# Local attention: mask added by VectorE out of PSUM, maximum from SBUF, subtraction on GpSimd

## The chip, the cores and the metric

The kernel runs on the 8 cores of one Trainium2 chip, four to a die. Each core does one sequence of a batch of eight, with no exchange between cores. The metric is device time in microseconds (us) of the slowest core. In the profile PE is TensorE's matmuls and PEld its weight loads, DVE is VectorE, ACT is ScalarE, POOL is GpSimd and SP is SyncE. DVE and ACT read PSUM, where matmuls leave their results; in this kernel GpSimd works on SBUF alone.

## The reference

Four gated blocks of cross attention and feed-forward layers run one after the other. The last block's second part is a stack of six local attention layers, each followed by a small feed-forward layer with GELU. The change is in the scores of these six layers.

```python
DEPTH = 6; HEADS = 16; DIM_HEAD = 64; WINDOW = 32; QK_SCALE = 8.0
...
q = l2norm(q) * qs
k = l2norm(k) * ksc
...
q = q * cos * scale + rotate_half(q) * sin * scale
k = k * cos * inv + rotate_half(k) * sin * inv
...
mask = (it < jb) | (it > jb + w) | (jb == -1)
sim = jnp.einsum('bhwie,bhwje->bhwij', bq, bk2) * QK_SCALE
sim = jnp.where(mask, -jnp.finfo(sim.dtype).max, sim)
attn = jax.nn.softmax(sim, -1)
out = jnp.einsum('bhwij,bhwje->bhwie', attn, bv2)
```

Each query of a window of 32 tokens sees the keys of its own window and of the one before, masked to a band of 33 keys.

## The kernel before

The program is written engine by engine, each engine's instructions in one fixed order, with semaphores between engines. The local layers are 24 turns (`STEPS`): 6 layers, 2 blocks of 128 tokens, 2 quads of heads. Turn k computes queries and keys of its quad, their norms and rotation, and the scores; the softmax, the sums over values and the output projection of turn k-1 are interleaved with it. Even turns run `first_turn_*`, odd turns `second_turn_*`. In an odd turn from the third on, the feed-forward layer of a finished block runs as well: the layer norm (its centring matmul is L1787 on PE), the up projection (L1808), the GELUs (L1965 on ACT), the product with the other half (L2123 on DVE), the down projection (L1820), the sum into `z` (L2132), and the copies into `xs` that the next layer's queries read.

The scores of a turn come in two halves b of four groups, 128 partitions by 4 x 96 columns each. Both halves use PSUM bank 5, one after the other.

- On PE, `scores_pe` first multiplies the identity with the mask in bf16 (`bandb`, L1636), which fills the bank with 0 or a large negative number, and then adds the products of queries and keys (L1642).
- On DVE, `centre_dve` takes the maximum of each row out of PSUM (L2041, signal `lo_mx`) and writes scores minus maximum to `centred_l` in SBUF (L2043, signal `lo_sub`). The signal `lo_sub` also tells PE that bank 5 is free (`first_scores_pe`, `rest_of_scores_pe`).
- On ACT, `exp_act` waits for `lo_sub` and writes the exponential (L1846).
- DVE sums it (L2047), inverts (L2049) and normalises (L2053); PE transposes (L1650) and multiplies with the values (L1666).

GpSimd does four products or sums of 128 x 512 a turn, in this order: L2011 (queries with the sine table), L2013 (keys with the sine table), L2016 (sum of the two key terms), L2020 (queries times their inverse norm, which makes `q_rot`). After some odd turns it also prepares the next layer's tables (L2000). DVE's L2113 gives L2020 its input, and DVE's L2117 makes `k_rot`, from the inverse norm that ACT writes (L1885). The first score matmul of a turn needs both. In odd turns DVE also copies the shifted block (L2088) that the centring matmul reads, and ACT the other half of it (L1942); DVE's L2098 and L2101 scale the normed block.

## Time and profile before

| | |
|---|---|
| runs: median, lowest, highest | 931.21, 919.48, 942.94 us |
| profiled execution, its own time | 931.93 us |
| its span on the slowest core (7) | 930.1 us |
| spans of the eight cores | 908.6 to 930.1 us |
| busy on core 7, share of the span | PE 71%, DVE 67%, ACT 51%, POOL 29% |
| mean granted clock, core 0 to core 7 | 0.847, 0.845, 0.851, 0.841, 0.843, 0.845, 0.815, 0.819 |

The profile lists the instructions of every engine with start and duration, and before an instruction the idle time of its engine with the instruction that ended it. The granted clock is TensorE's, as a share of 2.4 GHz. Busy shares are averages over stages with different limits; the local layers take the last third of the span, from about 588 us on.

### The profile page before, as it was taken

How to read it: one execution, taken by the hardware profiler on the slowest of the kernel's cores; microseconds unless marked ns; L12 is line 12 of the kernel's file. 1: busy time of each engine (PE TensorE's matmuls, PEld its weight loads, DVE VectorE, ACT ScalarE, POOL GpSimd, SP SyncE). 2: the span in 40 equal slices, each digit the busy share in tenths (PEclk: the TensorE clock that was granted, in tenths of full speed). 3: DMA queues.
4: the chain of work that ended last, by engine and by line, in shares of the span. 5: the costliest groups of instructions: out<-in, count | busy, mean ns of one | idle time of the engine just before them, and what ended most of it. 6: DMA issues, size and time to landing. Idle time of an engine off the chain costs nothing.

```text
span 930.1 us, 12898 instructions; the slowest of 8 cores (908.6 to 930.1 us)
## 1 busy us (share of the span) xinstructions
PE 663.5 (71%) x4746; PEld 408.0 (44%) x4746; DVE 624.7 (67%) x1344; ACT 473.7 (51%) x807; POOL 274.1 (29%) x240
## 2 busy tenths in 40 slices
PE   5798999699600007427798654789999999898885
PEld 2454334343300004124455212466676776666664
DVE  2684537843478896987466385567767778888883
ACT  4376656312410004654687361546666567767773
POOL 0563001640400000001454041443434444444540
PEclk9799998899955557557799765788888889999997
DMA  6374000000000000000000300311403114141110
GB/s 182 105 253 157 0 0 1 0 1 0 1 26 14 11 6 1 0 1 1 0 1 2 114 1 0 135 29 33 139 23 108 57 32 146 30 135 30 36 29 6
DMA packets 13150, 42.92 MB, mean 46 GB/s; under 512 B 3880, under 2 KB 5280, under 8 KB 10912
## 3 DMA queue, kind: packets, MB, share of 16 engines
q1 hardware_dynamic: 10960, 30.55, 10.9%
q10 hardware_dynamic: 2128, 11.55, 3.8%
q8 instruction: 38, 0.62, 0.3%
q14 instruction: 24, 0.20, 0.1%
HBM read 32.01 MB, written 0.13 MB: 35 GB/s over the span
## 4 chain that ended last, share of the span: by engine, by line
PE 49%; DVE 26%; ACT 12%; issue 9%; POOL 3%; DMA 1%; POOLq 0%; ACTq 0%; DVEq 0%; SPq 0%
PE ps L1620 5%; PE ps L1642 4%; PE ps L1691 4%; PE ps L354 4%; PE ps L245 3%; DVE big L979 3%; PE ps L361 3%; PE ps L248 2%; PE ps L1701 2%; PE ps L1666 2%; POOL big L2020 2%; DVE squares L975 2%; PE ps L677 2%; PE ps L558 1%; ACT scratch L415 1%
## 5 line engine op out<-in xcount | busy, mean ns | idle before, releaser
L466 POOL TENSOR_TENSOR scratch<-scratch,small 128x1024 f32<-128x1024 f32 x32 | 60.8, 1902 | 47.2 <-DVE small L521 47.2
L887 PE MATMUL ps<-small,constants 32*128 32x16 f32 x2 | 0.6, 378 | 94.6 <-DVE squares L1016 94.6
L2282 POOL TENSOR_SCALAR x<-x,small 128x512 f32<-128x512 f32 x4 | 6.2, 1564 | 194.2 <-DVE small L2328 194.2
L1691 PE MATMUL ps<-scratch,constants 128*128 128x512 f32 x96 | 56.0, 668 | 5.3 <-ACT log_variance L1869 5.2
L2020 POOL TENSOR_TENSOR big<-scratch 128x512 f32<-128x512 f32 x24 | 35.0, 1456 | 81.5 <-DVE scratch L2113 81.3
L266 DVE TENSOR_TENSOR xn<-ps,scratch 128x512 f32<-128x512 f32 (+1 forms) x33 | 22.1, 681 | 54.3 <-ACT scratch L261 54.2
L255 ACT ACTIVATE scratch<-ps 128x512 f32<-128x512 f32 (+1 forms) x34 | 19.8, 583 | 72.6 <-PE ps L245 72.6
L1620 PE MATMUL ps<-big 128*128 128x128 f32 x384 | 54.3, 301 | 2.2 <-ACT big L1854 2.2
L2011 POOL TENSOR_TENSOR scratch<-big 128x512 f32<-128x512 f32 x24 | 30.6, 1273 | 84.8 <-issue 47.4
L1620 PEld LDWEIGHTS ps<-big 128*128 128x128 f32 x384 | 50.9, 214 | 4.9 <-issue 3.6
L521 DVE TENSOR_REDUCE small<-scratch 128x16 f32<-128x1024 f32 x32 | 39.0, 1218 | 16.2 <-ACT scratch L444 15.6
L354 PE MATMUL ps<-constants,scratch 128*128 128x128 f32 x256 | 40.1, 307 | 11.4 <-ACT scratch L415 9.5
L1642 PE MATMUL ps<-big 64*64 64x96 f32 x768 | 45.8, 264 | 0.0
L410 ACT ACTIVATE big<-ps 128x1024 f32<-128x1024 f32 x32 | 32.8, 1024 | 23.0 <-PE ps L354 22.9
L245 PE MATMUL ps<-x,constants 128*128 128x512 f32 (+1 forms) x52 | 32.1, 727 | 15.4 <-DMA constants<-constants_d 10.3
L354 PEld LDWEIGHTS ps<-constants,scratch 128*128 128x128 f32 x256 | 31.7, 156 | 25.7 <-ACT scratch L415 21.5
L887 PEld LDWEIGHTS ps<-small,constants 32*128 32x128 f32 x2 | 0.5, 304 | 95.0 <-DVE squares L1016 95.0
L1642 PEld LDWEIGHTS ps<-big 64*64 64x64 f32 x768 | 36.1, 143 | 10.4 <-issue 10.4
L2041 DVE TENSOR_REDUCE small<-ps 128x4 f32<-128x384 f32 x48 | 26.2, 546 | 20.2 <-PE ps L1642 20.1
L248 PE MATMUL ps<-scratch,constants 128*128 128x512 f32 (+1 forms) x68 | 37.9, 641 | 1.5 <-ACT scratch L255 0.9
L415 ACT ACTIVATE scratch<-scratch 128x1024 f32<-128x1024 f32 x32 | 33.6, 1049 | 9.3 <-POOL scratch L466 9.3
L1863 ACT ACTIVATE scratch<-big 128x512 f32<-128x512 f32 x24 | 15.1, 630 | 44.5 <-DVE big L2063 44.5
(361 smaller groups left out, 1913.7 us busy)
## 6 DMA issues: line engine op xcount, KB each, us to landing
big<-local_attn ACTq DMA_DIRECT2D x4, 2050.0 KB, 10.6
big<-fside SPq DMA_DIRECT2D x8, 1024.0 KB, 7.2
xn<-y SPq DMA_DIRECT2D x24, 192.0 KB, 2.6
big<-local_attn SPq DMA_DIRECT2D x2, 2050.0 KB, 10.3
big<-y SPq DMA_DIRECT2D x24, 128.0 KB, 2.5
weights<-weights_d SPq DMA_DIRECT2D x1, 2164.0 KB, 14.0
big<-local_ffn ACTq DMA_DIRECT2D x4, 537.5 KB, 3.7
constants<-constants_d SPq DMA_DIRECT2D x1, 1296.5 KB, 13.9
```

The costliest lines, as they stand in the source:

```text
L245: nc.tensor.matmul(bank(c)[:, 0:w], C("centre"), part(src, c, w), start=True, stop=True).then_inc(sem("ln_centred"), 1)
L248: nc.tensor.matmul(bank(n + c - 1)[:, 0:w], C("mean"), part(sc2, c - 1, w), start=True, stop=True)\
L354: ins = nc.tensor.transpose(bank(TURN_BANK + a // 4)[:, a % 4 * P:(a % 4 + 1) * P], prob[j % 3][:, a * P:(a + 1) * P], ident)
L410: nc.scalar.activation(probT[b % 2][:, :, t, :], bank(TURN_BANK, 2).rearrange("p (a q) -> p a q", a=H // 2), ACT.Copy)\
L415: nc.scalar.activation(prob[j % 3], prob[j % 3], ACT.Exp).then_inc(sem("at_exp"), 1)
L466: nc.gpsimd.tensor_tensor(by_head(prob[j % 3]), by_head(prob[j % 3]), per_head(mx[j % 2]), ALU.subtract)\
L521: nc.vector.tensor_reduce(mx[j % 2].rearrange("p (r h) -> p r h", r=4), by_head(prob[j % 3]), AX.X, ALU.max)\
L1620: ins = nc.tensor.matmul(out[:, h * BT:(h + 1) * BT], LA(l, name)[:, at:at + P], xs[l % 2][:, WIN + blk * BT:WIN + (blk + 1) * BT], start= ...
L1642: ins = nc.tensor.matmul(bank(5)[rows, g * GK:(g + 1) * GK], q_rot[k % 2][rows, at:at + GQ], k_rot[rows, quad * PH + b * 2 + g // BG, firs ...
L1691: nc.tensor.matmul(bank(2), C("headsum"), squares, start=True, stop=True).then_inc(sem(signal), 1)
L2011: nc.gpsimd.tensor_tensor(by_pair(uq), by_pair(q_sw), shared_table(1, blk), ALU.mult).then_inc(sem("lo_uq"), 1)
L2020: nc.gpsimd.tensor_tensor(q_rot[k % 2], tq, rq, ALU.mult).then_inc(sem("lo_qbd1"), 1)
```

## The change

The mask matmul goes, and each score matmul starts its own result. `mask_dve` takes the place of `centre_dve`: one DVE instruction reads the scores out of PSUM, adds the mask in f32 (`band`, which lies in the constants) and writes `centred_l` in SBUF; a second one takes the maximum from there. A new signal, `lo_mask`, tells PE that bank 5 is free. The subtraction of the maximum, in place in `centred_l`, moves to GpSimd (`centre_pool`), which gives `lo_sub`. The conversion of the masks to bf16 before the local layers goes too.

```diff
@@ -172,7 +172,7 @@
-            "lf_up": ("dt_root", 2), "lf_g": ("dt_on", 4),
+            "lf_up": ("dt_root", 2), "lo_mask": ("dt_fanned", 1), "lf_g": ("dt_on", 4),
...
@@ -1598,7 +1598,6 @@
         ff_rstd, ff_xn, ff_gelu, ff_hid = xn[:, 0:BT], xn[:, BT:2 * BT], xn[:, 2 * BT:5 * BT], xn[:, 5 * BT:8 * BT]
         ff_y = y[:, 0:S]
         centred_l = small[:, 64:64 + 2 * NG * GK]
-        bandb = [identb_more[:, i * NG * GK:(i + 1) * NG * GK] for i in range(2)]
         pmx, psum_, prec = ([small[:, (2 * i + h) * NG:(2 * i + h + 1) * NG] for h in range(2)] for i in range(3))
         O_BANKS = 6, 4
         STEPS = DEPTH * LSTEPS
...
@@ -1633,15 +1632,14 @@
         def scores_pe(k, b):
 
             l, blk, quad = place_of(k)
-            nc.tensor.matmul(bank(5)[:, 0:NG * GK], identb[:], bandb[blk], start=True, stop=False, skip_group_check=True)
             for g in range(NG):
                 at = (b * NG + g) * GQ
                 first = blk * BT + g % BG * GQ
                 for e in range(2):
                     rows = slice(e * DH, (e + 1) * DH)
                     ins = nc.tensor.matmul(bank(5)[rows, g * GK:(g + 1) * GK], q_rot[k % 2][rows, at:at + GQ],
-                                           k_rot[rows, quad * PH + b * 2 + g // BG, first:first + GK], start=False,
-                                           stop=(g == NG - 1), skip_group_check=True)
+                                           k_rot[rows, quad * PH + b * 2 + g // BG, first:first + GK], start=True,
+                                           stop=True, skip_group_check=True)
             ins.then_inc(sem("lo_s"), 1)
 
         def probs_pe(b):
...
@@ -1717,14 +1715,14 @@
 
         def rest_of_scores_pe(pe, k):
 
-            pe.wait_ge(*need("lo_sub", 2 * k + 1))
+            pe.wait_ge(*need("lo_mask", 2 * k + 1))
             scores_pe(k, 1)
 
         def first_scores_pe(pe, k):
             pe.wait_ge(*need("lo_qbd1", k + 1))
             pe.wait_ge(*need("lo_kr", k + 1))
             if k > 0:
-                pe.wait_ge(*need("lo_sub", 2 * k))
+                pe.wait_ge(*need("lo_mask", 2 * k))
             scores_pe(k, 0)
 
         def turned_pe(pe, m, b):
...
@@ -2001,7 +1999,14 @@
                                               LA(l, scale).broadcast_to([P, BT]), ALU.mult)
             ins.then_inc(sem("lo_tables"), 1)
 
+        def centre_pool(pool, m, b):
+            pool.wait_ge(*need("lo_mx", 2 * m - 1 + b))
+            nc.gpsimd.tensor_tensor(by_group(centred_l, b), by_group(centred_l, b), per_key(pmx[b]), ALU.subtract)\
+                .then_inc(sem("lo_sub"), 1)
+
         def local_turn_pool(pool, k):
+            if k > 0 and k % 2 == 0:
+                centre_pool(pool, k, 1)
             n = k + 1
             l, blk, quad = place_of(k)
             pool.wait_ge(*need("lo_tables", 2 * l + blk + 1))
...
@@ -2011,6 +2016,8 @@
             nc.gpsimd.tensor_tensor(by_pair(uq), by_pair(q_sw), shared_table(1, blk), ALU.mult).then_inc(sem("lo_uq"), 1)
             pool.wait_ge(*need("lo_ksw", n))
             nc.gpsimd.tensor_tensor(by_pair(uk), by_pair(k_sw), shared_table(3, blk), ALU.mult).then_inc(sem("lo_uk"), 1)
+            if k % 2 == 1:
+                centre_pool(pool, k, 1)
             pool.wait_ge(*need("lo_uk", n))
             pool.wait_ge(*need("lo_ku", n))
             nc.gpsimd.tensor_tensor(tk, tk, uk, ALU.add).then_inc(sem("lo_ka"), 1)
...
@@ -2018,6 +2025,7 @@
             pool.wait_ge(*need("lo_ka", n))
             pool.wait_ge(*need("lo_rq", n))
             nc.gpsimd.tensor_tensor(q_rot[k % 2], tq, rq, ALU.mult).then_inc(sem("lo_qbd1"), 1)
+            centre_pool(pool, n, 0)
 
         def local_pool(pool):
             pool.wait_ge(sem("lo_zeroed"), 1)
...
@@ -2028,6 +2036,7 @@
                 e = ended_block(k)
                 if e is not None and e // 2 + 1 < DEPTH:
                     tables_pool(pool, e // 2 + 1, e % 2)
+            centre_pool(pool, STEPS, 1)
 
         def by_group(v, b):
             return half_of(v, b).rearrange("p (g k) -> p g k", k=GK)
...
@@ -2035,12 +2044,13 @@
         def per_key(v):
             return v.unsqueeze(2).broadcast_to([P, NG, GK])
 
-        def centre_dve(dve, m, b):
-            scores = by_group(bank(5), 0)
+        def mask_dve(dve, m, b):
+
+            band = C("band" if place_of(m - 1)[1] else "band_first")
             dve.wait_ge(*need("lo_s", 2 * m - 1 + b))
-            nc.vector.tensor_reduce(pmx[b], scores, AX.X, ALU.max).then_inc(sem("lo_mx"), 1)
-            dve.wait_ge(*need("lo_mx", 2 * m - 1 + b))
-            nc.vector.tensor_tensor(by_group(centred_l, b), scores, per_key(pmx[b]), ALU.subtract).then_inc(sem("lo_sub"), 1)
+            nc.vector.tensor_tensor(half_of(centred_l, b), bank(5)[:, 0:NG * GK], band, ALU.add).then_inc(sem("lo_mask"), 1)
+            dve.wait_ge(*need("lo_mask", 2 * m - 1 + b))
+            nc.vector.tensor_reduce(pmx[b], by_group(centred_l, b), AX.X, ALU.max).then_inc(sem("lo_mx"), 1)
 
         def sum_dve(dve, m, b):
             dve.wait_ge(*need("lo_p", 2 * m - 1 + b))
...
@@ -2088,7 +2098,7 @@
                 nc.vector.tensor_copy(ff_y[64:128, e % 2 * BT + 1:end], z[64:128, e % 2 * BT:end - 1]).then_inc(sem("lf_shifted"), 1)
             if back:
                 sum_dve(dve, m, 0)
-                centre_dve(dve, m, 1)
+                mask_dve(dve, m, 1)
             if front and k % 2 == 0:
                 swap_dve(dve, k)
             if back:
...
@@ -2126,7 +2136,7 @@
             if front:
                 if k % 2 == 0:
                     swap_dve(dve, k + 1)
-                centre_dve(dve, n, 0)
+                mask_dve(dve, n, 0)
             if e is not None:
                 dve.wait_ge(*need("lf_y", e + 1))
                 nc.vector.scalar_tensor_tensor(z[:, tokens_of(e % 2)], ff_down, LF(e // 2, "b2"), z[:, tokens_of(e % 2)], ALU.add, ALU.add)\
...
@@ -2139,9 +2149,7 @@
 
             for v in (v_first[0][0:WIN, :], v_first[1][0:WIN, :], k_rot[:, :, 0:WIN], xs[0][:, 0:WIN], xs[1][:, 0:WIN], xs[0][64:128, WIN:WIN + 1],
                       xs[1][64:128, WIN:WIN + 1], ff_y[64:128, 0:1]):
-                nc.vector.memset(v, 0.0)
-            for i, band in enumerate(("band_first", "band")):
-                ins = nc.vector.tensor_copy(bandb[i], C(band))
+                ins = nc.vector.memset(v, 0.0)
             ins.then_inc(sem("lo_zeroed"), 1)
 
         def local_dve(dve):
```

On GpSimd the subtractions are put between the instructions that were there. The first listing starts in the middle of an odd turn and ends at the start of the next odd one; before, its rows are L2016 and L2020, the tables (L2000), and the next even turn.

```order
L2016 TENSOR_TENSOR scratch<-scratch 128x512
L2020 TENSOR_TENSOR big<-scratch 128x512
L2000 TENSOR_TENSOR big<-constants,big 128x128 x4
L2011 TENSOR_TENSOR scratch<-big 128x512
L2013 TENSOR_TENSOR scratch<-big 128x512
L2016 TENSOR_TENSOR scratch<-scratch 128x512
L2020 TENSOR_TENSOR big<-scratch 128x512
L2011 TENSOR_TENSOR scratch<-big 128x512
```

With the change the same stretch has L2023, L2027 and L1998 in the places of L2016, L2020 and L2000; L2016 and L2018 are what L2011 and L2013 were, and L2004 is the subtraction.

```order
L2004 TENSOR_TENSOR small<-small 128x384
L2023 TENSOR_TENSOR scratch<-scratch 128x512
L2027 TENSOR_TENSOR big<-scratch 128x512
L2004 TENSOR_TENSOR small<-small 128x384
L1998 TENSOR_TENSOR big<-constants,big 128x128 x4
L2004 TENSOR_TENSOR small<-small 128x384
L2016 TENSOR_TENSOR scratch<-big 128x512
L2018 TENSOR_TENSOR scratch<-big 128x512
L2023 TENSOR_TENSOR scratch<-scratch 128x512
L2027 TENSOR_TENSOR big<-scratch 128x512
L2004 TENSOR_TENSOR small<-small 128x384
L2016 TENSOR_TENSOR scratch<-big 128x512
```

One subtraction (second half) now stands ahead of the sum of the key terms in the odd turn, one (first half) behind the queries' last product and ahead of the tables, one (second half) at the head of the even turn, and one (first half) behind its last product, ahead of the next turn's first.

On PE this is the end of an odd turn and the start of the even one, before: mask matmul and scores of the first half, down projection, values, mask matmul and scores of the second half, next queries and keys.

```order
L1636 MATMUL ps<-quantised,identity_bf 128x384
L1642 MATMUL ps<-big 64x96 x8
L1820 MATMUL ps<-xn,big 128x128 x3
L1666 MATMUL ps<-big 64x64 x2
L1666 MATMUL ps<-big,xn 64x64 x2
L1666 MATMUL ps<-big 64x64 x2
L1666 MATMUL ps<-big,xn 64x64 x2
L1636 MATMUL ps<-quantised,identity_bf 128x384
L1642 MATMUL ps<-big 64x96 x8
L1620 MATMUL ps<-big 128x128 x8
```

With the change:

```order
L1640 MATMUL ps<-big 64x96 x8
L1818 MATMUL ps<-xn,big 128x128 x3
L1664 MATMUL ps<-big 64x64 x2
L1664 MATMUL ps<-big,xn 64x64 x2
L1664 MATMUL ps<-big 64x64 x2
L1664 MATMUL ps<-big,xn 64x64 x2
L1640 MATMUL ps<-big 64x96 x8
L1619 MATMUL ps<-big 128x128 x8
```

The two mask matmuls are gone, and the scores' eight matmuls stand where they stood. On DVE the order is kept, with the addition in the place of the maximum, and the maximum in the place of the subtraction.

## Rows read from the trace of the kernel before

**Rows 1.** Cores 3 and 7: span and mean granted clock.
```profile
core 3: 916.6 us, clock 0.841
...
core 7: 930.1 us, clock 0.819
```

**Rows 2.** Windows of core 7, two stretches: busy time, clock, DMA.
```profile
690.00:720.00 30.00, 28.14 (x244) 20.52 (x240) 21.23 (x47) 19.99 (x40) 13.52 (x13) 0.81 0.24 78
840.00:870.00 30.00, 27.50 (x285) 20.64 (x284) 25.12 (x52) 21.27 (x42) 15.05 (x15) 1.00 0.10 26
```

**Rows 3.** Timeline of PE, 1.00 clock: start us, us, what [idle before]
```profile
795.83 0.49 PE L1787 MATMUL ps<-y,constants 128*128 128x128 f32 x2 [0.43 <-DVE y L2088]
...
821.44 0.49 PE L1787 MATMUL ps<-y,constants 128*128 128x128 f32 x2 [0.42 <-DVE y L2088]
...
828.77 0.34 PE L1636 MATMUL ps<-quantised,identity_bf 128*128 128x384 bf16 x1 [1.39 <-POOL big L2020]
829.04 0.88 PE L1642 MATMUL ps<-big 64*64 64x96 f32 x16
829.85 0.94 PE L1820 MATMUL ps<-xn,big 128*128 128x128 f32 x6
```

**Rows 4.** Timeline of DVE in the odd turn, 1.00 clock
```profile
822.66 0.56 DVE L2043 TENSOR_TENSOR small<-ps,small 128x384 f32<-128x384 f32 x1
823.13 0.55 DVE L2053 TENSOR_TENSOR big<-big,small 128x384 f32<-128x384 f32 x1
...
824.18 0.35 DVE L2101 TENSOR_SCALAR xn<-xn,big 128x128 f32<-128x128 f32 x1
...
826.91 0.68 DVE L2117 TENSOR_TENSOR big<-scratch 128x512 f32<-128x512 f32 x1
828.53 0.86 DVE L2123 SCALAR_TENSOR_TENSOR xn<-ps,big,xn 128x128 f32<-128x128 f32 x3 [0.94 <-ACT xn L1965]
```

**Rows 5.** Timeline of ScalarE: exponentials (L1846) and the GELUs (L1965)
```profile
806.01 0.52 ACT L1846 ACTIVATE big<-small 128x384 f32<-128x384 f32 x1
...
823.66 0.51 ACT L1846 ACTIVATE big<-small 128x384 f32<-128x384 f32 x1
...
827.63 0.87 ACT L1965 ACTIVATE xn<-ps,big 128x128 f32<-128x128 f32 x3
...
831.99 0.52 ACT L1846 ACTIVATE big<-small 128x384 f32<-128x384 f32 x1
```

**Rows 6.** Timeline of GpSimd in the odd turn
```profile
820.03 1.26 POOL L2016 TENSOR_TENSOR scratch<-scratch 128x512 f32<-128x512 f32 x1 [0.51 <-DVE scratch L2068]
827.08 1.64 POOL L2020 TENSOR_TENSOR big<-scratch 128x512 f32<-128x512 f32 x1 [5.78 <-DVE scratch L2113]
```

**Rows 7.** DVE: L2088 twice; all of L2053 and L2068 (ns min/median/max)
```profile
820.40 0.98 DVE L2088 COPY y<-z 64x127 f32<-64x127 f32 x1
...
917.15 0.22 DVE L2088 COPY y<-z 64x127 f32<-64x127 f32 x1
...
L2053 DVE TENSOR_TENSOR big<-big,small x48: 546/558/1294, 601.9 to 912.1; 128x384 f32<-128x384 f32 x48
...
L2068 DVE TENSOR_TENSOR scratch<-ps,big x24: 677/680/692, 591.2 to 896.2; 128x512 f32<-128x512 f32 x24
```

**Rows 8.** GpSimd by line: ns min/median/max
```profile
L466 POOL TENSOR_TENSOR scratch<-scratch,small x32: 1899/1902/1907, 31.0 to 503.8; 128x1024 f32<-128x1024 f32 x32
...
L2000 POOL TENSOR_TENSOR big<-constants,big x48: 393/395/397, 578.1 to 881.3; 128x128 f32<-128x128 f32 x48
...
L2011 POOL TENSOR_TENSOR scratch<-big x24: 1268/1272/1280, 589.7 to 894.0; 128x512 f32<-128x512 f32 x24
```

**Rows 9.** Timeline of PE, clock 0.81
```profile
712.75 0.55 PE L1787 MATMUL ps<-y,constants 128*128 128x128 f32 x2
...
720.39 0.37 PE L1636 MATMUL ps<-quantised,identity_bf 128*128 128x384 bf16 x1 [0.93 <-POOL big L2020]
...
741.22 0.56 PE L1787 MATMUL ps<-y,constants 128*128 128x128 f32 x2
```

## The prediction

> **What bounds the kernel now.** I read the list of cores first, then the clock by windows, then the timeline of one pair of turns, because the change touches the local layers alone. The profiled execution took 931.93 us: 930.1 us is the span of core 7, the slowest core [rows 1], and 1.8 lies around it. The median of the runs shown, 931.21, is 0.7 us below, and the runs spread from 919.48 to 942.94, so 2% (18.6 us) is about what a measurement of this kernel can tell from no change. The clock explains much of that spread: core 7 had a granted clock of 0.81 in one stretch of the local layers and 1.00 in a later one [rows 2], and core 3, whose mean clock is higher, ended 13.5 us earlier [rows 1].
>
> The local layers are 24 turns, and an odd and an even turn together make a pair that repeats. I count inside a pair from C, the start of the layer norm's centring matmul (L1787). From C to the next C is 25.61 us at full clock (795.83 to 821.44 [rows 3]) and 28.47 us at 0.81 (712.75 to 741.22 [rows 9]). At full clock no engine bounds the pair alone. PE waits for DVE's copy before C, and 1.39 us for GpSimd before the first mask matmul (L1636) of an odd turn [rows 3]. GpSimd had itself idled 5.78 us there, for DVE [rows 6]. ScalarE goes from the exponential of the second half (823.66) to the GELUs (827.63) without a gap, since no wait stands on those rows, and DVE then waits 0.94 for the GELUs [rows 4, 5]. So a delay of that exponential is a delay of the GELUs.
>
> **What the change removes: 4 mask matmuls a pair.** The score matmuls begin 0.27 us after the mask matmul (828.77 to 829.04 [rows 3]). All four are worth 1.1 us a pair, 12 us in 11 pairs; at 0.81 each is some 0.33 (0.27/0.81, an estimate), 1.3 a pair. Only where PE is the last to come does this reach the end. The two conversions of the mask to bf16 lay in the layer before, off this chain; I count them as nothing.
>
> **What it moves on DVE: nothing in length.** Maximum and subtraction become addition and maximum. The subtraction out of PSUM takes 0.56 us (822.66 [rows 4]), and I take the addition, which reads the same bank and one SBUF operand, as the same. The bank comes free after the first of the two, half a microsecond earlier than now, but PE is still busy with other matmuls when either second half is due, so this gives nothing.
>
> **What it adds on GpSimd: 48 subtractions of 128x384.** The kernel already has GpSimd products and subtractions with an operand broadcast along the row: 1.90 us for 1024 columns and 0.395 for 128 [rows 8]. The line through these gives 0.82 us for 384. With two full operands, 128x512 takes 1.27 [rows 8]; with the 0.395 row that line gives 0.98. I take 0.82, as the operands are those of the 1024 row, and 0.98 as the upper end. A handover to GpSimd adds 0.08. The centred scores thus come 0.9 us later after the score matmuls than now.
>
> **Who stands behind the new waits.** In the listing of GpSimd the subtraction of the first half now stands right behind the queries' last product (L2020), so it holds back the next turn's L2011 and L2013; the one of the second half stands between L2013 and L2016 in odd turns, and at the head of even turns. L2011 ran well ahead of need before an odd turn; the 5.78 us gap absorbs the delay of L2016.
>
> **The shared SBUF access.** A copy by DVE (L2088) that starts while GpSimd runs L2016 (820.03 to 821.29 [rows 6]) ends 0.09 us after it, having taken 0.98 instead of 0.22 [rows 7]. The normalisation (L2053, two SBUF operands) takes 0.55 to 1.29, and a product with one operand in PSUM (L2068) never more than 0.69 [rows 7]. So I let copies and two-operand products wait until a GpSimd instruction ends, and the new addition not. For the scaling L2101, SBUF to SBUF with scalars, the trace has no such meeting: between not delayed and delayed to the end of the subtraction (0.21 us below), I take the delay, as the copy is nearest; without it the forecast would be 2 us lower. The Trainium skill, "SBUF — State Buffer", section "Who interferes with whom", says that whichever of the two engines issues first keeps the shared ports for its whole instruction, and that copies and scalings are among those that ask for them; by that rule the delay of L2101 stands, and the rows of the copy agree.
>
> **The sum at full clock.** *From C to the exponential of the next first half.* The maximum of the second half ends at C+1.78, when the subtraction ended until now (823.22). DVE's normalisation is issued at C+1.69 (823.13 [rows 4]), ahead of GpSimd's subtraction, which therefore runs from C+2.20 to C+3.02. The exponential starts at C+3.08 instead of C+2.22 (823.66 [rows 5]): 0.86 later, and so are the GELUs, and DVE's L2123 ends at C+8.81 instead of C+7.95 (829.39). L2101 waits for the subtraction, +0.21. The keys' root on ScalarE comes 0.86 later too, so that L2117 (826.91 [rows 4]) no longer precedes L2020 but meets it: the second of them ends at C+7.69, where L2020 ends now at C+7.28 (827.08 and 1.64 us [rows 6]), +0.41. The mask saves 0.27 of it. The down projection (L1820) waited for the score matmuls at C+8.41 (829.85 [rows 3]); it now waits for L2123 and starts at C+8.87. DVE turns to the addition at C+8.73, the maximum ends at C+9.87, the subtraction at C+10.77, and the exponential starts at C+10.83. It starts now at C+10.18 (806.01), or C+10.55 in pairs where ScalarE also issues a weight transfer (831.99) [rows 5]. Lost: 0.65 or 0.28.
>
> *From there to the next C* it is 15.43 us now (806.01 to 821.44). DVE's chain through the even turn loses 0.10, since L2011 waits behind a subtraction and the normalisation behind L2011. The mask of the next turn's scores is gone, which saves some 0.3, as PE is the last there. The copy before C is held by L2011, which now stands behind the subtraction, where L2016 held it: it ends 0.17 earlier. ScalarE's part of the same shift follows an exponential that is 0.57 later and just fits, or ends 0.3 late where a weight transfer is issued ahead of it. So 15.3, or 15.7.
>
> Together a pair loses 0.5 to 0.6: I take 0.55, for a core at full clock through 11 pairs 6 us, plus 0.5 in the last turn, where nothing covers the subtraction.
>
> **At 0.81** the DVE and GpSimd steps keep their length and PE's grow. PE waits 0.93 for GpSimd once in an odd turn [rows 9] and is busy for most of the rest, so three of the four masks (1.0 us) are gained in full, while the later exponential, of which 0.3 is covered there, costs 0.5. I take a gain of 0.5 a pair, an estimate, with bounds of -1.3 and +0.55.
>
> Core 7 had some six pairs at 0.81 and five at 1.00: -3.0 + 2.8 + 0.5, nearly nothing. Core 3, if it was at full clock throughout, goes from 916.6 to 923 and stays behind core 7. With the subtraction at 0.98 instead of 0.82, two chains a pair lose 0.16 each, 3.5 us. So 931.93 becomes 932.2 by the one value and 935.7 by the other; I stay nearer to the first, 933 us.
>
> **Rivals.** *PE is the bound everywhere* (0.17): then all masks count, 12 to 14 us, 918. For it speaks the stretch at 0.81; against it the waits for GpSimd and DVE at C and at the first scores. Below 913 it needs core 7 to be at full clock as well, 906; that is 0.06 of these 0.17.
>
> *GpSimd's queue sets the pace, and it is slower* (0.15): L2016 stands behind the subtraction in odd turns. If L2101 comes when the subtraction has just ended, L2016 takes the SBUF access first and L2101 waits 1.27 more; if the normalisation also comes behind the subtraction, 0.82 more. Both are on the chain to L2020 and the GELUs: some 1.5 to 2 us a pair with what is lost already, 17 to 22 us, 952. It decides when the maximum ends before the normalisation is issued, which now differs by 0.09 us the other way. The Trainium skill, "GPSIMD Engine Reference", section "Engine selection", sends elementwise arithmetic to VectorE because two-input operations take about twice as long on GpSimd; twice the 0.56 of the row would be 1.1 us a subtraction, 0.3 above my value, and by it the estimate would be 939.
>
> *The change doesn't do what it says:* excluded, as the listing of PE has no mask matmul left and that of GpSimd has the subtractions.
>
> **How the numbers follow.** Forecast 0.68, PE bound 0.17, GpSimd's queue 0.15. The range reaches from the first rival's 918, less 2 for the clock of the day, to 950, where the queue costs 1.5 a pair and more. Faster than 913: 0.06. Slower than 950: 0.14. The rest is within 2%.
>
> **What would show it.** No L1636; the GpSimd subtraction at 0.8 to 1.0 us; at full clock the exponential after C some 0.9 us later, DVE's wait before L2123 longer, L1820 waiting for L2123; the pair at 26.1 there and 28.0 at 0.81. The forecast is wrong if PE's waits at C and at the first scores shrink by more than the masks, if L2101 or L2053 take 1 us and more in odd turns, or if core 7's clock differs for the whole run.

## The result: 2.1 percent slower, and the profile after

The changed kernel took 946.38 us (median of 11 runs), the kernel before 937.81 in the 10 runs beside them: ratio 1.0211, 95% interval [1.0157, 1.0265]. Forecast were 933 us and no change. In many executions of either kernel some pairs of cores run part of the local layers at a granted clock of 0.81, the changed kernel's slowest core among them, so lengths are compared below between stretches of the same clock, and the ratios, here and below, unlike the medians, leave out executions in which one die was over 1 percent longer than the other at a lower clock or that were over 1.5 percent above the fastest.

The profiled execution took 949.91 us against 931.93. Core 7, at full clock this time when it entered the local layers, answers to core 3 of before [rows 1], which took 916.6:
```profile
core 2: 948.1 us, clock 0.791
...
core 7: 933.4 us, clock 0.822
```

These are windows of core 7 after, from one C to the next as in the prediction (C is now L1785), the last one without a front half: length, busy us of PE, its weight loads, DVE, ACT and POOL with counts, granted clock, DMA share, GB/s.
```profile
626.54:655.27 28.73, 25.35 (x226) 19.56 (x226) 21.87 (x46) 18.53 (x36) 15.37 (x17) 0.88 0.13 33
655.27:681.21 25.94, 22.55 (x227) 16.55 (x227) 23.46 (x46) 18.46 (x36) 15.32 (x17) 1.00 0.35 124
...
790.50:816.38 25.88, 22.48 (x226) 16.54 (x227) 23.46 (x46) 18.58 (x36) 15.32 (x17) 1.00 0.14 34
816.38:842.31 25.93, 22.54 (x226) 16.53 (x226) 23.45 (x46) 18.46 (x36) 15.31 (x17) 1.00 0.36 127
842.31:870.71 28.40, 25.17 (x227) 19.27 (x227) 22.36 (x46) 18.53 (x36) 15.38 (x17) 0.88 0.10 27
...
897.25:920.18 22.93, 17.12 (x154) 12.99 (x154) 12.84 (x29) 11.91 (x24) 6.91 (x6) 0.75 0.06 16
```
The same of core 3 before:
```profile
626.13:651.74 25.61, 23.11 (x231) 16.97 (x231) 21.48 (x46) 18.44 (x36) 12.24 (x12) 1.00 0.14 35
651.74:677.53 25.79, 23.18 (x230) 16.89 (x230) 21.81 (x46) 18.39 (x36) 12.23 (x12) 1.00 0.36 127
...
882.95:903.37 20.42, 15.58 (x157) 11.69 (x157) 12.15 (x29) 11.89 (x24) 1.64 (x1) 0.89 0.06 17
```
A weight transfer runs in some of the pairs (DMA share 0.36 against 0.14; before, 25.79 us against 25.61), so each is compared with the pair in its own place. A pair that stays at 1.00 has grown by 0.13 to 0.27 us. But four of the ten pairs of core 7 ran at 0.88 and were 28.4 to 28.7 us long, one ran at 0.93 (26.54). From the first C to the last the eleven stretches took 293.64 us against 277.24: 12.1 of the 16.4 are the four pairs at 0.88, 0.9 the one at 0.93, 0.9 the five clean ones, 2.5 the last stretch.

TensorE in the first of these pairs, in which the clock fell, and in the second, in which it didn't, on core 7 after:
```profile
631.60 0.34 PE L1664 MATMUL ps<-big 96*64 96x64 f32 x4 [0.30 <-ACT big L1848]
...
634.09 0.88 PE L1640 MATMUL ps<-big 64*64 64x96 f32 x16 [1.24 <-POOL big L2027]
635.39 1.60 PE L1818 MATMUL ps<-xn,big 128*128 128x128 f32 x6 [0.42 <-DVE xn L2133]
...
639.44 3.37 PE L1619 MATMUL ps<-big 128*128 128x128 f32 x16
...
662.82 0.88 PE L1640 MATMUL ps<-big 64*64 64x96 f32 x16 [1.24 <-POOL big L2027]
664.11 0.91 PE L1818 MATMUL ps<-xn,big 128*128 128x128 f32 x6 [0.41 <-DVE xn L2133]
```
and the granted clock in the first of them (the figure behind the five busy times), microsecond by microsecond:
```profile
634.00:635.00 1.00, 0.88 (x16) 0.72 (x16) 0.62 (x3) 0.98 (x4) 0.00 (x0) 1.00 0.00 0
635.00:636.00 1.00, 0.61 (x3) 0.64 (x4) 0.97 (x3) 1.00 (x1) 0.00 (x0) 0.71 0.00 0
636.00:637.00 1.00, 1.00 (x7) 0.78 (x8) 0.29 (x1) 0.52 (x2) 0.63 (x1) 0.50 0.06 16
...
641.00:642.00 1.00, 1.00 (x7) 1.00 (x7) 0.44 (x2) 0.00 (x0) 0.61 (x1) 0.50 0.00 0
642.00:643.00 1.00, 1.00 (x7) 0.85 (x7) 0.43 (x3) 0.63 (x1) 0.57 (x1) 0.88 0.00 0
```
Of TensorE's waits in this part of the odd turn, 1.39 us of before [rows 3] became 0.30, 1.24 and 0.42. Behind the last of them its clock fell to 0.50 (1.2 GHz) for some 7 us, and the same matmuls took 1.60 us in place of 0.91. The pair is 2.8 us longer than the next one, and 3.1 longer than the one in its place before. Two of the three waits are new, and both follow the late exponential: the wait for ScalarE's copy of the probabilities and the one for the GELUs' products. At C TensorE now waits 0.63 to 0.73 us for ScalarE's half of the copy (L1940), in place of 0.43 for VectorE's. The second pair shows that the same waits don't always bring the fall. The Trainium skill, "TensorE: Matmul & The Clock Gate", section "A second HAM failure mode: psum-queue depth-cycling", tells of a kernel in which frequent short idling of TensorE between groups of matmuls makes the clock swing between its two levels; these rows agree, with waits of 0.3 to 1.24 us.

At 0.81, on core 2 after, TensorE, VectorE and GpSimd in one pair:
```profile
664.60 0.56 PE L1785 MATMUL ps<-y,constants 128*128 128x128 f32 x2 [0.20 <-ACT y L1940]
...
668.92 1.86 PE L1806 MATMUL ps<-xn,big 128*128 128x128 f32 x12 [0.87 <-issue]
...
693.05 0.56 PE L1785 MATMUL ps<-y,constants 128*128 128x128 f32 x2 [0.20 <-ACT y L1940]
...
667.65 1.17 DVE L2111 TENSOR_SCALAR xn<-xn,big 128x128 f32<-128x128 f32 x1
...
666.44 1.07 POOL L2004 TENSOR_TENSOR small<-small 128x384 f32<-128x384 f32 x1 [0.77 <-DVE small L2053]
667.47 1.26 POOL L2023 TENSOR_TENSOR scratch<-scratch 128x512 f32<-128x512 f32 x1
```
The pair is 28.45 us, as before [rows 9]. The layer norm's scale and shift (L2111) came 0.18 us after GpSimd's key sum (L2023) and took 1.17 us in place of the 0.35 of [rows 4]; the up projection's matmuls (w1, L1806) waited 0.87 for it.

The metric goes by the slowest core. From the first C to the last, core 2 after took 298.8 us, core 7 before 290.2: five pairs at 0.81 are alike on both, the pair that leaves 0.81 adds 0.6, the four pairs behind it, two of which fell, add 4.7, and the last stretch 3.5 (22.52 at a clock of 0.84 against 19.07 at 1.00). Core 2 also came to its first C 8.9 us later than core 7 of before did (636.15 against 627.27), in stages that the change doesn't touch.

### The profile page after: what moved, and what is told of

It reads as the page before. It is cut to its first block, busy times and chain, and to the rows that moved or that the text cites. A ratio compares the mean times of both kernels' runs of the same rounds, so it can differ in the third digit from the quotient of the medians.

```text
span 948.1 us, 12848 instructions; the slowest of 8 cores (928.9 to 948.1 us)
## 1 busy us (share of the span) xinstructions
PE 675.2 (71%) x4698; PEld 415.3 (44%) x4698; DVE 641.0 (68%) x1342; ACT 474.2 (50%) x807; POOL 315.1 (33%) x288
## 4 chain that ended last, share of the span: by engine, by line
PE 31%; DVE 31%; issue 13%; ACT 12%; POOL 10%; DMA 3%; ACTq 1%; POOLq 0%; DVEq 0%; SPq 0%
PE ps L245 4%; PE ps L354 3%; POOL big L2027 3%; DVE big L979 3%; POOL small L2004 3%; PE ps L248 3%; PE ps L361 2%; PE ps L677 2%; DVE squares L975 2%; DVE big L2073 2%; PE ps L558 1%; POOL scratch L2018 1%; DVE big L2063 1%; DVE scratch L2123 1%; POOL scratch L2016 1%
## 5 line engine op out<-in xcount | busy, mean ns | idle before, releaser
L2004 POOL TENSOR_TENSOR small<-small 128x384 f32<-128x384 f32 x48 | 42.9, 893 | 106.4 <-DVE small L2053 106.4
L1640 PE MATMUL ps<-big 64*64 64x96 f32 x768 | 48.0, 272 | 12.7 <-POOL big L2027 11.8
L521 DVE TENSOR_REDUCE small<-scratch 128x16 f32<-128x1024 f32 x32 | 39.0, 1218 | 16.2 <-ACT scratch L444 15.7
L1640 PEld LDWEIGHTS ps<-big 64*64 64x64 f32 x768 | 38.2, 149 | 20.2 <-POOL big L2027 15.3
L2027 POOL TENSOR_TENSOR big<-scratch 128x512 f32<-128x512 f32 x24 | 32.7, 1364 | 36.5 <-DVE scratch L2123 36.3
L1844 ACT ACTIVATE big<-small 128x384 f32<-128x384 f32 x48 | 24.9, 519 | 35.8 <-POOL small L2004 35.8
L2063 DVE TENSOR_TENSOR big<-big,small 128x384 f32<-128x384 f32 x48 | 39.6, 825 | 0.8
L718 POOL TENSOR_TENSOR big<-big 128x512 f32<-128x512 f32 x8 | 12.9, 1624 | 78.4 <-ACT big L706 78.4
```

What stands on the lines that cost most here:

```text
L521: nc.vector.tensor_reduce(mx[j % 2].rearrange("p (r h) -> p r h", r=4), by_head(prob[j % 3]), AX.X, ALU.max)\
L1640: ins = nc.tensor.matmul(bank(5)[rows, g * GK:(g + 1) * GK], q_rot[k % 2][rows, at:at + GQ], k_rot[rows, quad * PH + b * 2 + g // BG, firs ...
L2004: nc.gpsimd.tensor_tensor(by_group(centred_l, b), by_group(centred_l, b), per_key(pmx[b]), ALU.subtract)\
L2027: nc.gpsimd.tensor_tensor(q_rot[k % 2], tq, rq, ALU.mult).then_inc(sem("lo_qbd1"), 1)
L2063: nc.vector.tensor_tensor(by_group(prob_l, b), by_group(prob_l, b), per_key(prec[b]), ALU.mult)\
```

## The experiments

Four kernels shared a chip (e1 to e4), then four (e5 to e8), three (e9 to e11) and one. Times are medians, ratios go by the kernel before on the same chip.

| kernel | us | ratio, 95% interval | pairs at 1.00, us | of 80 pairs, falls | pairs at 0.81, us | first C to last, us (cores) |
|---|---|---|---|---|---|---|
| before | 919 to 922 | 1 | 25.61, 25.80 | 1 | 28.49 | 277.2 (6) |
| e5 after again | 943.34 | 1.0233 [1.0154, 1.0312] | 25.9 | 32 | 28.45 | 292.9 (6) |
| e1 values late | 926.59 | 1.0038 [1.0015, 1.0060] | 25.53 | 12 | | 278.9 (8) |
| e2 before, values late | 921.91 | 1.0022 [1.0007, 1.0037] | 25.61, 25.82 | 4 | | 278.2 (8) |
| e3 matmuls fill the wait | 924.06 | 1.0043 [1.0029, 1.0057] | 25.9 | 0 | | 281.4 (8) |
| e4 before, ScalarE delayed | 934.51 | 1.0166 [1.0148, 1.0185] | 25.9 | 50 | | 289.5 (8) |
| e6 three edits | 935.07 | none | 25.53 | 0 | 28.46 | 276.5 (6) |
| e7 subtraction alone | 952.95 | 1.0334 [1.0275, 1.0394] | 26.28 | 11 | 29.37 | 291.4 (2) |
| e8 mask alone | 945.99 | 1.0255 [1.0196, 1.0313] | 27.56, 27.94 | 0 | 28.2, 28.4 | 299.3 (4) |
| e9 key sum held | 938.33 | 1.0183 [1.0094, 1.0272] | 25.9 | 38 | | 291.8 (8) |
| e10 e6, key sum held | 929.81 | 1.008 [0.9984, 1.0177] | 25.53 | 0 | 27.63 | 276.6 (4) |
| e11 odd half on VectorE | 930.78 | 1.0116 [1.0051, 1.0180] | 26.40 | 0 | | 286.9 (8) |
| e12 e11, key sum held | 933.37 | 1.0115 [1.0059, 1.0171] | 25.92 | 0 | | 281.0 (8) |

The pairs are those of the eight cores in the profiled run; a fall is a pair below 1.00 that is neither at 0.81 nor on the way to or from it (of the 80, e5 and e6 have 10 at 0.81, e8 and e10 20, e7 34). The row of before has the profile above. The last column is the mean length of the eleven stretches on the cores of that one profiled run that never were at 0.81, with the number of these cores; the changed kernel's first profile has 293.0 (4). It is the column to read causes by: all four runs of e5 had cores at 0.81, and of those that count in the ratios of e1, e3 and e4 at most one of e1's six, so part of e5's 2.3 percent goes with that clock.

**e1, e2: ScalarE's order.** In odd turns that end a block the copy of the values (0.58 us) moves from between the exponential and the GELUs to behind them; e1 in the changed kernel, e2 in the one before.
```diff
             if front:
-                values_act(act, k)
+                if e is None:
+                    values_act(act, k)
                 logk_act(act, n)
...
                 outputs_act(act, m, 0)
+            if front and e is not None:
+                values_act(act, k)
```


> The changed kernel, with one edit in ScalarE's order: in odd turns with a feed-forward layer the copy of the values (0.49 us) goes from ahead of the GELUs to behind the second table load. Theory CLOCK: the change loses its time because PE's wait for the GELUs' products (0.41 us, new) comes right behind its wait for GpSimd (1.24 us), and TensorE's granted clock then falls to 0.50 for some 7 us. With the GELUs 0.49 us earlier that second wait is gone, so the falls go: pairs at full clock take 25.6 to 25.9 us instead of up to 28.7, cores at full clock end at 912 to 920 instead of 927 to 931, and the whole takes about 933 (the cores at 0.81 still set it). Theory QUEUE (rival): the time is lost in the waits for GpSimd and ScalarE themselves and the clock only goes along with them; then the edit gives at most its 0.4 us a pair, 4 us, and the kernel stays above 940.

> The kernel before, with the same edit of ScalarE's order. There PE does not wait for the GELUs' products, so both theories expect no change beyond 3 us against the kernel before, and hardly any fall of the clock inside pairs. If it is faster by more than 5 us, the edit has a worth of its own and the first run must be read against this one.

In e1, core 0, the wait for the copied probabilities is gone and the one for the GELUs is 0.15 or less. Against the expectation twelve pairs of 80 still fall, all to 0.94; windows of e1, one that fell and one that did not:
```profile
625.98:652.64 26.66, 23.70 (x227) 18.00 (x227) 21.47 (x46) 18.52 (x36) 15.71 (x17) 0.94 0.11 29
...
679.29:704.83 25.54, 22.53 (x226) 16.51 (x227) 22.46 (x46) 18.44 (x36) 15.70 (x17) 1.00 0.11 30
```
So the subtraction on GpSimd can stay, and nearly all of the loss goes with ScalarE's delay: of the 15.7 us that e5 lies above before in the last column, 1.7 are left. In the kernel before, without that delay, the edit gains nothing.

**e3: TensorE kept busy.** The changed kernel with three matmuls without use ahead of the wait for the first scores in odd turns; the wait for the free bank, not shown, moves ahead of them.
```diff
+            if ended_block(k) is not None:
+                for i in range(3):
+                    nc.tensor.matmul(bank(5)[:, 0:NG * GK], identb[:], fill, start=True, stop=True, skip_group_check=True)
             pe.wait_ge(*need("lo_qbd1", k + 1))
```


> The changed kernel, with three bf16 matmuls of 128x384 without use, into the free bank 5, on PE ahead of the first scores' wait in odd turns with a feed-forward layer (0.8 us of the 1.24 us that PE stands still there; all else as in the changed kernel, one conversion of a mask added ahead of the local layers). Theory CLOCK: PE stands still for less, the clock does not fall, pairs at full clock 25.9 to 26.1 us, time about 934 to 938. Theory QUEUE: more work and nothing gained, 946 or more.

TensorE in e3, core 0:
```profile
632.85 0.34 PE L1665 MATMUL ps<-big 96*64 96x64 f32 x4 [0.29 <-ACT big L1852]
...
635.40 0.88 PE L1641 MATMUL ps<-big 64*64 64x96 f32 x16 [0.80 <-DVE big L2131]
636.64 0.91 PE L1822 MATMUL ps<-xn,big 128*128 128x128 f32 x6 [0.36 <-DVE xn L2137]
```
Work that computes nothing takes away three quarters of the loss (4.2 us of 15.7 are left): the short waits are still there, the long one is 0.80, and no pair on any core of the profiled run falls. What is left is 25.9 us a pair against 25.7 in the mean, and the last stretch (22.4 against 20.1 in the mean).

**e4: the delay alone.** The kernel before with one ScalarE copy without use ahead of the second half's exponential.
```diff
+            if e is not None:
+                nc.scalar.activation(identb_more[:, 1408:2048], identb_more[:, 768:1408], ACT.Copy)
             if back:
                 exp_act(act, m, 1)
```


> The kernel before, with one ScalarE copy of 640 bf16 columns without use (about 0.74 us) ahead of the second half's exponential in odd turns with a feed-forward layer: the same delay of the GELUs as the change makes, with the mask matmul and all of GpSimd as before. Theory CLOCK: PE now waits for the GELUs' products behind its wait for GpSimd, the clock falls in many pairs at full clock (0.88 and 28.5 us there), and the time rises by 10 to 15 us. Theory QUEUE: 0.2 to 0.4 us a pair, 2 to 5 us in all, and pairs at 1.00.

Nothing of the change is in it, and most pairs fall to 0.94, some to 0.88. TensorE on core 0 there:
```profile
654.10 0.34 PE L1666 MATMUL ps<-big 96*64 96x64 f32 x4 [0.18 <-ACT big L1850]
...
656.64 0.34 PE L1636 MATMUL ps<-quantised,identity_bf 128*128 128x384 bf16 x1 [1.28 <-POOL big L2022]
656.90 1.42 PE L1642 MATMUL ps<-big 64*64 64x96 f32 x16
```
The clock fell behind the 1.28 already (the sixteen score matmuls took 1.42 us in place of 0.88), so the wait at the down projection (w2) isn't needed for it; core 2 of the same run had the same waits and 25.9 us in all its pairs. The one fall of the kernel before (core 4, the pair from 754.05, 27.16 us) stands behind the long wait alone:
```profile
761.39 0.34 PE L1636 MATMUL ps<-quantised,identity_bf 128*128 128x384 bf16 x1 [1.40 <-POOL big L2020]
761.66 1.43 PE L1642 MATMUL ps<-big 64*64 64x96 f32 x16
```

**e5 to e8: the two halves.** e5 is the changed kernel. e7 keeps the mask on TensorE, and VectorE only copies the scores; e8 keeps all three steps on VectorE, out of SBUF.
e7:
```diff
+            nc.tensor.matmul(bank(5)[:, 0:NG * GK], identb[:], bandb[blk], start=True, stop=False, skip_group_check=True)
...
-            nc.vector.tensor_tensor(half_of(centred_l, b), bank(5)[:, 0:NG * GK], band, ALU.add).then_inc(sem("lo_mask"), 1)
+            nc.vector.tensor_copy(half_of(centred_l, b), bank(5)[:, 0:NG * GK]).then_inc(sem("lo_mask"), 1)
```
e8, where centre_pool is called nowhere:
```diff
             nc.vector.tensor_reduce(pmx[b], by_group(centred_l, b), AX.X, ALU.max).then_inc(sem("lo_mx"), 1)
+            dve.wait_ge(*need("lo_mx", 2 * m - 1 + b))
+            nc.vector.tensor_tensor(by_group(centred_l, b), by_group(centred_l, b), per_key(pmx[b]), ALU.subtract).then_inc(sem("lo_sub"), 1)
```


> The changed kernel itself, for a ratio on the same chip as the three below. CLOCK (the late exponential puts a second wait of TensorE behind its first one in each odd turn, and the granted clock falls behind that wait): ratio 1.012 to 1.025, odd-even pairs of 27.1 us at a granted clock of 0.94 or 28.7 us at 0.88 among pairs of 25.9 us at 1.00. QUEUE (each pair is longer at whatever clock): pairs of 25.9 us or more at 1.00 everywhere and no fall; the pairs of 25.9 us alone would give no more than ten times 0.2 us and the tail, a ratio of 1.004.

> Half of the change: the mask stays with TensorE's matmul, VectorE only copies the scores from PSUM, takes the maximum from SBUF, and GpSimd subtracts. If the exponential made late by GpSimd is what opens the hole before the w2 matmuls, and the mask matmul after the first wait fills it only in part (0.25 us of the 0.41 us wait): some pairs still fall to 0.94 or 0.88, ratio 1.003 to 1.018. If instead the loss came from VectorE's masked addition or from the matmul that TensorE lost, nothing falls: ratio 1.000 to 1.004.

> The other half: the mask added by VectorE in the copy, maximum and subtraction on VectorE from SBUF, nothing on GpSimd. If the late exponential is the cause: VectorE's three steps end some 0.3 us later than the two of before and 0.5 us sooner than with GpSimd, the exponential of the second half starts at C+2.5, the w2 matmuls wait 0.1 us or less, the clock stays at 1.00 in nearly all pairs, pairs of 25.3 to 25.7 us, ratio 0.995 to 1.003. If the missing mask matmul (0.25 us less work for TensorE in each half) is what lets the clock fall: pairs at 0.94 and 0.88 here too, ratio 1.01 or more.

e7 was slower than expected: beside the falls its pair at 0.81 is 0.9 longer than before's, with the same wait at the w1 matmuls as in the changed kernel (0.87 to 0.88 us) and four mask matmuls more. e8 went against my expectation: no falls, but pairs of 27.6 to 27.9 us at full clock. VectorE, GpSimd and TensorE in e8, core 0, ahead of a C:
```profile
706.32 1.08 DVE L2044 TENSOR_TENSOR small<-small 128x384 f32<-128x384 f32 x1
...
708.23 1.26 DVE L2089 COPY y<-z 64x127 f32<-64x127 f32 x1
...
705.72 1.27 POOL L2011 TENSOR_TENSOR scratch<-big 128x512 f32<-128x512 f32 x1
708.14 1.26 POOL L2014 TENSOR_TENSOR scratch<-scratch 128x512 f32<-128x512 f32 x1 [1.16 <-DVE scratch L2069]
...
709.54 0.49 PE L1785 MATMUL ps<-y,constants 128*128 128x128 f32 x2 [1.60 <-DVE y L2089]
```
The subtraction, which read PSUM in the kernel before (0.56 [rows 4]), now has both operands in SBUF and waits for GpSimd; it pushes the copy (L2089) behind GpSimd's key sum (L2014), and TensorE waits 1.60 us at C in place of 0.43 [rows 3]. So the mask on VectorE gains nothing while the subtraction stays there too: on cores that stayed off 0.81 e8 took 299.3 us from the first C to the last against 292.9 in e5, though the two ratios overlap. The Trainium skill, "SBUF — State Buffer", section "Who interferes with whom", states that an instruction of VectorE with two SBUF inputs contends with a GpSimd instruction that reads SBUF, and one with a single SBUF input doesn't; 1.08 against 0.56 agrees. And the wait of 1.60 us at C did not lower the clock in any pair.

**e6, e9, e10: three edits, and the hold.** e6 is the changed kernel with e1's order, e3's matmuls, and the last turn's subtractions on VectorE. e9 (on the changed kernel) and e10 (on e6) hold the key sum back:
```diff
             pool.wait_ge(*need("lo_ku", n))
+            if ended_block(k) is not None:
+                pool.wait_ge(*need("ln_done", LN_LOCAL + 2 + ended_block(k)))
             nc.gpsimd.tensor_tensor(tk, tk, uk, ALU.add).then_inc(sem("lo_ka"), 1)
```


> The changed kernel with three edits: ScalarE's copy of the values moved behind the GELU work in odd turns that end a block, three TensorE matmuls without use ahead of the wait for the first scores, and in the last turn the subtraction back on VectorE. CLOCK: no pair falls below a granted clock of 1.00, pairs are 25.5 us, the last stretch is 20.4 us as in the kernel before; ten pairs by 0.15 us gained against 25.7 give 1 to 2 us: ratio 0.997 to 1.000, so within 2 percent, at best a little faster than both. If the GpSimd subtraction costs by itself wherever it stands: pairs of 25.9 us and a ratio of 1.004 or more.

> The changed kernel, and in the odd turns that end a block GpSimd's sum of the keys also waits until the layer norm's scale and shift on VectorE is done, so the two can no longer meet. BLOCKED (at a granted clock of 0.81 the subtraction on GpSimd puts the key sum in front of the scale and shift, which takes 1.17 us in place of 0.35 and makes TensorE wait 0.87 us for the w1 matmuls): on cores at 0.81 that wait goes and the pair falls from 28.45 to 27.6 to 28.0 us; at 1.00 nothing changes, 25.9 us and falls to 0.94 and 0.88 as before. NOT BLOCKED: 28.45 us stays at 0.81. Ratio by either 1.010 to 1.025.

> The kernel with the three edits (values late, matmuls without use, last subtraction on VectorE) and the same hold of the key sum. Where cores run at 1.00: pairs of 25.5 us, spans of 914 to 919 us as without the hold. Where they run at 0.81: BLOCKED says 27.6 to 28.1 us a pair in place of 28.46 and spans of 929 to 932 us; NOT BLOCKED says 28.46.

In e9's profiled run no core was at 0.81, so it only shows that the hold changes nothing at 1.00. e6 and e10 had cores at both clocks. e6, core 0:
```profile
625.30:653.77 28.47, 26.70 (x229) 19.91 (x230) 22.18 (x46) 18.70 (x36) 15.63 (x17) 0.81 0.10 27
```
e10, core 0:
```profile
626.72:654.36 27.64, 26.71 (x230) 19.93 (x230) 21.33 (x46) 18.59 (x36) 15.66 (x17) 0.81 0.10 28
...
790.88:816.41 25.53, 23.02 (x230) 16.79 (x230) 22.46 (x46) 18.43 (x36) 15.65 (x17) 1.00 0.11 30
```
The hold gives 0.83 us a pair at 0.81, with VectorE's busy time down by 0.85: what was blocked. Neither kernel is measurably faster than the one before. Six of e6's seven runs had cores at 0.81, so it has no ratio; the seventh took 920.64 us, the kernel before 918.68 to 922.13 in its runs without such cores. e10's interval holds 1. In the local layers alone e10's one profile is shorter: 276.6 us against 277.2 on cores off 0.81, and 288.3 against 290.3 on those that began at 0.81. On cores off 0.81 their last stretch is still 21.2 us against 20.4.

**e11, e12: one subtraction of four back.** The second half's in odd turns is done by VectorE from SBUF; e12 adds the hold.
```diff
+            if m % 2 == 1 and b == 1:
+                dve.wait_ge(*need("lo_mx", 2 * m))
+                nc.vector.tensor_tensor(by_group(centred_l, b), by_group(centred_l, b), per_key(pmx[b]), ALU.subtract).then_inc(sem("lo_sub"), 1)
```


> The changed kernel with one of the four subtractions of a pair, that of the second half in odd turns, back on VectorE (from SBUF). CLOCK through the late exponential: the exponential starts at C+2.4 instead of C+2.94, the w2 matmuls no longer wait and start near C+8.5 instead of C+8.84, pairs of 25.5 to 25.8 us at 1.00 without a fall; with the tail's 1 to 2 us the ratio is 1.000 to 1.005. If the three other subtractions are enough to let the clock fall: pairs at 0.94 and 0.88 stay, ratio 1.012 or more. If VectorE becomes the bound as with all four on VectorE: pairs of 27.5 us at 1.00.

> The kernel with the odd turns' second subtraction on VectorE, and GpSimd's key sum held until the layer norm's scale and shift is done. BLOCKED (VectorE's subtraction out of SBUF took 1.04 us in place of 0.56 because the key sum ran beside it): it takes 0.56, the wait of 0.93 us ahead of the transposes shrinks to about 0.45, pairs of 25.5 to 26.0 us at a granted clock of 1.00 in place of 26.40, no falls; with a last stretch of 22 to 23 us against 20.4 in the kernel before, a ratio of 1.002 to 1.007. NOT BLOCKED (VectorE's own three steps are the length): 26.4 us stays, ratio 1.0116 as without the hold.

No pair of either falls. But e11's are 26.40 us, 0.6 over my upper figure, for a reason that stands in its rows, core 0:
```profile
684.31 1.04 DVE L2054 TENSOR_TENSOR small<-small 128x384 f32<-128x384 f32 x1
...
683.67 1.27 POOL L2021 TENSOR_TENSOR scratch<-scratch 128x512 f32<-128x512 f32 x1
...
685.88 0.64 PE L1648 MATMUL ps<-constants,big 128*96 128x128 f32 x4 [0.93 <-DVE big L2064]
```
With the hold the wait is 0.45 and the pair 25.92, in the range expected. e12's ratio misses its own (1.002 to 1.007), as one of the three runs in it had two cores at 0.81 and took 933.37; the two without took 925.65 and 926.37, 0.7 percent above before, of which 1.3 us are the last stretch (21.76 against 20.43).

## Why the prediction was wrong

- **The step that failed is the pair's term of 0.55 us in the section "The sum at full clock".** The chain behind it was right: exponential at C+3.08 by the forecast, C+2.94 in the pair from 655.27 (658.21); the down projection now waiting for L2123 (L2133 after) at C+8.87, measured C+8.84. But the forecast priced the late exponential at an unchanged clock, by the length of the delay that it hands on, and let the next stages return most of it. It took the clock as a given state of a core, though it named a clock that differs as what could prove it wrong. The new waits lower the clock: on cores off 0.81 ten pairs grew by 13.3 us (257.1 to 270.5), 1.33 a pair, which is 0.13 to 0.27 in those that stay at 1.00 and 0.9 to 3.1 in those that fall. The range of 916 to 950 holds the 946 by luck, as its upper part was meant for GpSimd's queue.
- **The sum itself:** its parts, 10.83 and 15.3 or 15.7, make pairs of 26.13 to 26.53 us, 0.6 over before in the mean and not 0.55; nothing hangs on that. ScalarE's half of the copy, which it let end on time or 0.3 late, is what TensorE waits for at C, 0.2 to 0.3 us longer than before.
- **What carries this:** on cores off 0.81 the change costs the local layers 15.7 us (e5). The delay alone makes the kernel before lose 12.3 (e4), taking the delay away leaves 1.7 (e1), filling TensorE's wait leaves 4.2 (e3). So it is shown that the delay of ScalarE's work brings the falls and that the falls are most of the loss. What exactly sets off a fall is not. That it needs the wait at w2 was my theory at the time of e1 to e4; e4's rows speak against it. Whatever falls often (after, e4, e7, e9) has the 0.18 to 0.30 us wait for the copied probabilities, and of the kernels that fall rarely or never only e3 has it, with the next wait filled; that is a pattern and not a test. The long wait can do it alone, though seldom: one pair of 80 fell before and four in e2. Which spacing of the waits decides, and why a pair with the same waits can escape, stays open: e11's 0.93 and 1.38 us, further apart, bring no fall.
- **GpSimd's subtraction** was priced at 0.82 with 0.98 as the upper end: 0.83 where it stands alone, 0.89 in the mean of all 48. In odd turns it takes 1.07 and starts at C+1.83, beside VectorE's normalisation and not behind it at C+2.20, so that two errors nearly cancel in the exponential's start. The estimate of 1.1 by the Trainium skill, "GPSIMD Engine Reference", section "Engine selection", lies above the 0.83 that it took alone.
- **The delay of L2101 (0.21)** didn't come at full clock, where L2111 took 0.35; the forecast was too high there.
- **At 0.81 the gain of 0.5 a pair failed:** it is nought (28.45 us against 28.49). The masks' gain is there, as e7 without it is 0.9 longer, but the rival "GpSimd's queue" happened in this state alone: L2111 lost the SBUF access to the key sum and TensorE waited 0.87 more. The hold gave 0.83 back (e10 against e6). The forecast had bounded this with +0.55, but as a sum, not as this block.
- **The last turn** was given 0.5 us; the last stretch grew by 2.5 on core 7. With its subtractions on VectorE (e6) it is 21.16 at a clock of 0.89, against 20.42 at the same 0.89 before and 22.93 at 0.75 in the changed kernel. On core 0 after, at 0.88, it is 21.91, so some 1.0 of the 2.5 goes with the clock; the 0.7 that e6 leaves was not settled.
- **The rivals:** PE bound everywhere is refuted at both clocks. The queue as sole cause is too: at a steady 1.00 the pair grows by 0.13 to 0.27 us, at a steady 0.81 not at all.

## What to carry to other kernels

A delay off TensorE's path is not free because the next stage absorbs it: ask which new waits TensorE gets out of it, and look at the granted clock microsecond by microsecond behind them. When a step moves from reading PSUM to reading SBUF, look up what GpSimd runs beside it, at each granted clock, since that can change who issues first: at 0.81 the key sum started 0.18 us ahead of the scale and shift, at 1.00 0.12 us behind it (658.14 and 658.02 in the pair from 655.27). A few matmuls without use in a wait are a cheap test of whether a loss is a clock or a chain.

## What was not expected of the hardware

A wait of 0.42 us behind one of 1.24 was followed by 7 us at 0.50, where waits of 1.60, 0.46 and 1.39 us in one turn (e8) were not, and the 1.39 alone was in one pair of 80 before and in four of e2. Three small matmuls in such a wait (0.65 us) kept the clock at 1.00 through every pair of the eight cores in e3's profiled run. And a scale of 128x128 on VectorE took 1.17 us in place of 0.35 when it was issued 0.18 us behind a GpSimd sum.
